# Third hop: the sum made transposed, its border columns kept on chip; gram stage: GpSimd's gathers and scatters by turns

## The edit

In the third hop the operands of the sum's matmul change places: the gathered rows are the stationary operand, in two halves of 128 columns, and `mw` moves, so that the sum comes out transposed and is copied straight into `xT`; the two transposes of a tile's sum go, and so does the tile `h`. The first and last column of each transposed sum are kept in SBUF (`ends`), in place of two small stores of each tile to DRAM and their reload; at the end they are turned back for the border sum. In the gram stage GpSimd issues a gather and a scatter by turns, and SyncE's stores of the gathered rows are spread over all groups.

```diff
--- before.py
+++ after.py
...
-        shop = [sb(f"shop{k}", [H2, 2, F]) for k in (1, 2, 3)]
+        shop = [sb(f"shop{k}", [H2, 2, F]) for k in (1, 2)]
...
-                            while kept < ET - OWN_RANK and kept < 2 * g - 4:
+                            while kept < ET - OWN_RANK and kept * GROUPS < (ET - OWN_RANK) * g - 6 * GROUPS:
...
                     @block.gpsimd
                     def _(pool):
...
-                        for u in range(ET - OWN_RANK):
-                            if u >= R7:
-                                pool.wait_ge(own_put[u % R7], 16 * (u // R7))
-                            pool.indirect_dma_start(xo[:, u % R7, :], None, d["x"], bass.IndirectOffsetOnAxis(ap=dstJ[:, OWN_RANK + u:OWN_RANK + u + 1], axis=0),
-                                                    bounds_check=node_top, oob_is_err=False).then_inc(own_got[u % R7], 16)
-                        run_beside(pool, records, 0, REC_GRAM)
+                        records.begin(pool)
+                        for u in range(REC_GRAM):
+                            if u < ET - OWN_RANK:
+                                if u >= R7:
+                                    pool.wait_ge(own_put[u % R7], 16 * (u // R7))
+                                pool.indirect_dma_start(xo[:, u % R7, :], None, d["x"], bass.IndirectOffsetOnAxis(ap=dstJ[:, OWN_RANK + u:OWN_RANK + u + 1], axis=0),
+                                                        bounds_check=node_top, oob_is_err=False).then_inc(own_got[u % R7], 16)
+                            records.pool(pool, u)
...
                     @block.scalar
...
                 def tmp(name, shape, dt=F32):
...
-                xs, h = tmp("xs", [P, R7, ZW if k == 1 else F]), tmp("h", [P, R7, F])
+                xs = tmp("xs", [P, R7, ZW if k == 1 else F])
...
-                fr, lr = tmp("fr", [H2, 2, F]), tmp("lr", [H2, 2, F])
+                fr = tmp("fr", [H2, 2, F])
+                if k < 3:
+                    h, lr = tmp("h", [P, R7, F]), tmp("lr", [H2, 2, F])
...
+                    ends = tmp("ends", [P, 2, 2, ET])
+                    ends_done, s_flip, s_flipped = s("ends"), s("s_flip"), s("s_flipped")
...
-                            def boundary(u):
-                                sp.wait_ge(h_ready, u + 1)
-                                sp.dma_start(edges[0, u:u + 1, 0:F], h[0:1, u % R7, :]).then_inc(stored[u % R7], 16)
-                                sp.dma_start(edges[1, u:u + 1, 0:F], h[P - 1:P, u % R7, :]).then_inc(stored[u % R7], 16)
-
...
-                                if u >= 3:
-                                    boundary(u - 3)
-                            for u in range(ET - 3, ET):
-                                boundary(u)
-                            for r in range(R7):
-                                sp.wait_ge(stored[r], 32 * n7)
-                            for x, t in ((0, fr), (1, lr)):
-                                sp.dma_start(t[:], edges[x, :, 0:F].rearrange("(h p) f -> p h f", h=2)).then_inc(s_in, 16)
...
                     @block.scalar
                     def _(act):
...
                         def evacuate(u):
...
-                            if u >= R7:
-                                act.wait_ge(stored[u % R7], (32 if k == 3 else 16) * (u // R7))
-                                if k == 3:
-                                    act.wait_ge(tb_done, u - R7 + 1)
-                            nc.scalar.activation(h[:, u % R7, :], ps[u % RING][:], ACT.Copy).then_inc(h_ready, 1)
+                            if k < 3:
+                                if u >= R7:
+                                    act.wait_ge(stored[u % R7], 16 * (u // R7))
+                                nc.scalar.activation(h[:, u % R7, :], ps[u % RING][:], ACT.Copy).then_inc(h_ready, 1)
+                            else:
+                                if u >= RING:
+                                    act.wait_ge(mm_done, u - 3)
+                                    act.wait_ge(ends_done, u - 3)
+                                nc.scalar.activation(xT[:, u % RING, 6:8, :], ps[u % RING][:].rearrange("p (c j) -> p c j", c=2), ACT.Copy).then_inc(h_ready, 1)
...
                         def turned(u):
...
-                            nc.scalar.activation(xT[:, u % RING, 4:8, :], pT[1][:], ACT.Copy).then_inc(xb_ready, 1)
+                            nc.scalar.activation(xT[:, u % RING, 4:6, :], pT[1][:, 0:2, :], ACT.Copy).then_inc(xb_ready, 1)
...
                         def norm(u):
...
+                            pe.wait_ge(h_ready, u + 1)
...
-                                pe.transpose(pT[1][:, c, :], ins[:, u % RING, 1, P * c:P * c + P], ident[:])
-                            pe.wait_ge(h_ready, u + 1)
-                            for c in range(2):
-                                last = pe.transpose(pT[1][:, 2 + c, :], h[:, u % R7, P * c:P * c + P], ident[:])
+                                last = pe.transpose(pT[1][:, c, :], ins[:, u % RING, 1, P * c:P * c + P], ident[:])
...
-                            pe.matmul(ps[r][:], mw[:, r, :], xs[:, u % R7, 0:F], start=True, stop=True).then_inc(ps_ready, 1)
+                            if k < 3:
+                                pe.matmul(ps[r][:], mw[:, r, :], xs[:, u % R7, 0:F], start=True, stop=True).then_inc(ps_ready, 1)
+                            else:
+                                for c in range(2):
+                                    last = pe.matmul(ps[r][:, P * c:P * c + P], xs[:, u % R7, P * c:P * c + P], mw[:, r, :], start=True, stop=True)
+                                last.then_inc(ps_ready, 1)
...
-                        pe.wait_ge(s_in, 32)
-                        for x in range(2):
-                            for c in range(2):
-                                last = pe.matmul(ps[x][0:H2, :], laterh[:, c, H2 * x:H2 * x + H2], fr[:, c, :], start=(c == 0), stop=(c == 1))
-                        last.then_inc(s_sum, 1)
-                        if k == 3:
+                        if k < 3:
+                            pe.wait_ge(s_in, 32)
+                            for x in range(2):
+                                for c in range(2):
+                                    last = pe.matmul(ps[x][0:H2, :], laterh[:, c, H2 * x:H2 * x + H2], fr[:, c, :], start=(c == 0), stop=(c == 1))
+                            last.then_inc(s_sum, 1)
+                        else:
+                            pe.wait_ge(ends_done, ET)
+                            for x in range(2):
+                                for c in range(2):
+                                    last = pe.transpose(ps[x][0:H2, P * c:P * c + P], ends[:, c, 0, H2 * x:H2 * x + H2], ident[:])
+                            last.then_inc(s_flip, 1)
+                            pe.wait_ge(s_flipped, 2)
+                            for x in range(2):
+                                for c in range(2):
+                                    for b in range(2):
+                                        last = pe.matmul(ps[2 + x][:, P * c:P * c + H2], fr[:, b, P * c:P * c + P], laterh[:, b, H2 * x:H2 * x + H2], start=(b == 0), stop=(b == 1))
+                            last.then_inc(s_sum, 1)
...
-                                if x == 0:
-                                    pe.wait_ge(s_h, 2)
-                                else:
+                                if x == 1:
...
-                                for c in range(8):
+                                for c in range(6):
...
+                                pe.wait_ge(s_h, 2)
...
                         def add(u):
...
+
+                        def keep_ends(u):
+                            dve.wait_ge(h_ready, u + 1)
+                            v.tensor_copy(ends[:, :, :, u], xT[:, u % RING, 6:8, 0:P:P - 1]).then_inc(ends_done, 1)
...
                         def sums(u):
...
+                                if u >= 1:
+                                    keep_ends(u - 1)
...
+                            keep_ends(ET - 1)
...
-                        dve.wait_ge(s_sum, 1)
-                        for x in range(2):
-                            v.tensor_tensor(shop[k - 1][:, x, :], ps[x][0:H2, :], lr[:, x, :], ALU.add).then_inc(s_h, 1)
+                        if k < 3:
+                            dve.wait_ge(s_sum, 1)
+                            for x in range(2):
+                                v.tensor_tensor(shop[k - 1][:, x, :], ps[x][0:H2, :], lr[:, x, :], ALU.add).then_inc(s_h, 1)
...
+                            dve.wait_ge(s_flip, 1)
+                            for x in range(2):
+                                v.tensor_copy(fr[:, x, :], ps[x][0:H2, :]).then_inc(s_flipped, 1)
+                            dve.wait_ge(s_sum, 1)
+                            for x in range(2):
+                                v.tensor_tensor(sT[:, x, 6:8, :], ps[2 + x][:].rearrange("p (c j) -> p c j", c=2)[:, :, 0:H2],
```

(4 more changed lines are left out.)

## The program it belongs to

```python
x = layernorm(x + gnn(x, edge_index, ...))        # 3 x (h @ W, gather, scale, segment_sum, batch norm)
def spmm(v):
    return segment_sum(edge_weight[:, None] * v[src], dst, num_segments=n)
hops = [h1 := spmm(x), h2 := spmm(h1), h3 := spmm(h2)]
out = layernorm(x + einsum('nik,iok->no', stack([x, h1, h2, h3], 2), weight))
```

## Where the time went without the edit

| what | value |
|---|---|
| time, median of 3 runs | 4698.55 us (4698.47 to 4700.15) |
| the profiled execution: its own time, its span | 4712.13 us, 4710.2 us |
| TensorE matmul busy | 3725.2 us (79%) |
| VectorE, ScalarE, GpSimd busy | 2390.7 (51%), 1971.9 (42%), 2398.7 us (51%) |
| bytes moved by DMA | 910.16 MB, mean 193 GB/s |
| TensorE in the chain that ended last | 21% of the span, 15% of it the products of the third hop |

### One profiled run, no edit

The page is one execution under the profiler, slowest core; times in us unless marked ns, Lnnn a source line. Parts: engine busy times, 40 slices in busy tenths (PEclk is TensorE's granted clock), DMA queues, the critical chain, the costliest instruction groups (busy, mean ns, idle before and its releaser), DMA issues. The chain is left out here.

```text
span 4710.2 us, 77141 instructions
## 1 busy us (share of the span) xinstructions
PE 3725.2 (79%) x17758; PEld 2883.2 (61%) x17758; DVE 2390.7 (51%) x11049; ACT 1971.9 (42%) x5298; POOL 2398.7 (51%) x2373
## 2 busy tenths in 40 slices
PE   3777667758766766776599998888799799999998
PEld 2233456646645645555377776666577588888887
DVE  4888400035533344554477776666577434443343
ACT  0055344424423422222066665666577433333332
POOL 0775445766567747677200001545455366666664
PEclk9899899979979978787699999999899899999999
DMA  3035899869868865555188887999688433333332
GB/s 121 12 45 131 266 395 386 273 179 270 254 159 215 244 176 169 150 166 158 52 275 284 283 280 250 270 267 272 194 253 249 147 115 114 113 116 115 114 114 83
DMA packets 634369, 910.16 MB, mean 193 GB/s; under 512 B 117761, under 2 KB 508336, under 8 KB 634026
## 3 DMA queue, kind: packets, MB, share of 16 engines
q1 hardware_dynamic: 524266, 682.21, 45.9%
q0 software_dynamic: 107424, 223.06, 17.7%
q10 hardware_dynamic: 2352, 1.21, 0.1%
HBM read 602.81 MB, written 349.88 MB: 202 GB/s over the span
## 5 line engine op out<-in xcount | busy, mean ns | idle before, releaser
L1915 PE MATMUL h_pz<-l1w,h_xT 128*128 128x256 f32 x3136 | 723.8, 384 | 1.5 <-issue 1.5
L1215 PE MATMUL a_ps<-a_xs,a_mw 128*128 128x257 f32 x1176 | 448.7, 469 | 337.0 <-issue 150.4
L1915 PEld LDWEIGHTS h_pz<-l1w,h_xT 128*128 128x128 f32 x3136 | 580.0, 190 | 86.6 <-issue 1.9
L1778 POOL DMA_INDIRECT h_xs<-z_rows,other x196 | 195.7, 998 | 808.0 <-DVE h_xs L1985 630.0
L745 PEld LDWEIGHTS a_pg<-a_ty 128*128 128x128 f32 x2352 | 508.0, 217 | 102.0 <-ACT a_ty L922 3.8
L745 PE MATMUL a_pg<-a_ty 128*128 128x260 f32 (+1 forms) x2352 | 557.3, 364 | 3.0 <-ACT a_ty L922 3.0
L1778 POOL DMA_INDIRECT h_xs<-hop,idxh x392 | 397.1, 1013 | 218.0 <-PE h_ps L1934 138.3
L829 POOL DMA_INDIRECT a_xs<-l_rows,idx x392 | 404.2, 1031 | 153.5 <-issue 103.6
L1215 PEld LDWEIGHTS a_ps<-a_xs,a_mw 128*128 128x128 f32 x1176 | 205.5, 218 | 409.0 <-issue 191.2
L1491 PE MATMUL z_pz<-hmap,z_xT 128*128 128x256 f32 x1568 | 418.6, 390 | 23.8 <-ACT z_xT L1541 22.1
L1700 PE MATMUL n_pz<-l1w,n_zT 128*128 128x256 f32 x1568 | 406.6, 382 | 0.0
(11 more groups left out here) (461 smaller groups left out, 7975.8 us busy)
## 6 DMA issues: line engine op xcount, KB each, us to landing
g_xr<-in_xw SPq DMA_DIRECT2D x98, 556.0 KB
l_rows<-g_xr SPq DMA_DIRECT2D x98, 556.0 KB
l_rows<-a_ty SPq DMA_DIRECT2D x392, 139.0 KB
z_hin<-l_rows SPq DMA_DIRECT2D x98, 556.0 KB
z_rows<-z_o SPq DMA_DIRECT2D x98, 520.0 KB
a_xd<-l_rows SPq DMA_DIRECT2D x392, 128.5 KB
z_xin<-in_x SPq DMA_DIRECT2D x98, 512.0 KB
n_zin<-z_rows SPq DMA_DIRECT2D x392, 128.0 KB
```

The source lines that it names most:

```text
L1215: pe.matmul(ps[u % NPS][:, 0:W1], mw[:, u % RING, :], xs[:, r, 0:W1], start=True, stop=True).then_inc(ps_ready, 1)
L1778: pool.indirect_dma_start(xs[:, r, :], None, table_of, bass.IndirectOffsetOnAxis(ap=idx[:, u:u + 1], axis=0), bounds_check=top, oob_is_err ...
L1915: last = pe.matmul(pz[u % 2][:], xT[:, r, c, :], kept_w[c // 2][:, c % 2, :], start=(c == 0), stop=(c == 7))
```

## Forecast, written ahead of the run

The prediction took DMA, then GpSimd's scatter tail, to bound the gram stage and TensorE the third hop. It summed 4698.5 - 30 (gram stage) - 33 (third hop) + 3 (border sum) = 4638 us, range 4615 to 4668.

## Measured

The edit saved 1.7% of the run time.

The changed kernel takes 4620.14 us (median of 4, 4617.74 to 4623.06) against 4699.35 us for the kernel before on the same chip: ratio 0.9827, 95% interval 0.981 to 0.9844, which is 73 to 89 us faster. The profiled execution of the kernel before was 13 us above the median of its timed ones, so the two traces lie 89 us apart (spans 4710.2 and 4621.3 us) and the medians 79.

What follows compares the result with a forecast made beforehand.

Steps and rivals of the forecast that it cites:

- The gram stage: Gram stage: DMA bounds the stream; alternating gathers and scatters removes most of GpSimd's 40 us scatter tail, gaining 30 us.
- The feared case: Gram stage: SyncE's ordered queue waits for gathers, 88 us over 98 groups; about 4750 us, chance of slower 0.05.
- The third hop: Third hop: two transposes go (0.22 us), the sum takes 0.48 us for 0.43; net 0.17 us a tile, 33 us.
- TensorE never rests (200.00 of 200 us) at full clock, with the other engines far below: Third hop: TensorE taken as the limit, so VectorE's small copies and ScalarE's shorter copy lie off the path.
- The tail: Kernel's end: border sum's 16 narrow instructions behind a trip to VectorE and back, 0.17 us each, some 3 us more.
- The other half of the feared case: Third hop, same slower case of about 4750 us: the narrow matmuls eat the gain from the dropped transposes.

## Review

### Why the prediction was right, and one term of it too small

The change made the kernel 79 us faster, 4699 to 4620 us, where 61 us were predicted (4638 us, range 4615 to 4668). Two thirds of it come from the third hop, where a tile fell from 4.86 to 4.56 us (60 us over 196 tiles), and one third from the gram stage. With the third hop changed alone the kernel was 58 us faster (50 to 65), with the gram stage alone 29 us (21 to 37).

**The gram stage was right.** The prediction said that DMA bounds the stream, that GpSimd's scatters form a tail of 40 us behind it, and that by turns the stream ends where it did and the stage a few microseconds behind it, for 30 us. The stream from first to last product stayed at 391 us, the idle time before the next stage went from 39.9 to 11.1 us, and the stage became 28.4 us shorter. That DMA is what bounds the stream fits its unchanged length at a DMA share of 1.01 in both kernels, but no run tested it alone. The feared case, that SyncE's ordered queue would wait for gathers and slow the groups, did not come up. (Its price of 4750 us, for groups that take 0.9 us more and a hop that gains nothing, is 10 us below the sum of its own terms: 4698.5 + 88 - 30 + 3 = 4759.5.)

**The third hop had the right sign and half the size**: 33 us predicted, 60 measured. The step that failed is "TensorE never rests (200.00 of 200 us) at full clock, with the other engines far below". From this followed that only TensorE's own instructions count, and that ScalarE's shorter copy lies off the path. What TensorE's instructions gave was near enough: two transposes less, 0.22 us; the sum's four narrow instructions took 0.447 us (0.11 each, predicted 0.12) in place of 0.434; together 0.205 us a tile, 40 us, where 0.17 and 33 us were reckoned.

The other 0.10 us a tile, 20 us, was a wait of the products for ScalarE's copy, which the busy share hides. Before, ScalarE copied four transposed blocks (512 columns, 0.60 us) in one instruction; the copy ended at 4660.78 us in one tile, and the products' first weight load started at 4660.85, 0.03 us ahead of its matmul; over all tiles the medians are 0.07 us from copy to load and 0.03 us of lead. After the change the sum no longer passes through this copy, the copy has 256 columns and 0.38 us, ends 0.20 us before the load, and the load starts 0.11 us ahead of its matmul. Runs showed it both ways. When in the kernel before ScalarE copied half and VectorE the other half, counted on a semaphore that TensorE already waited for, with all matmuls and transposes kept and one of four PSUM tiles of the sum given up, the kernel was 17 us faster (10 to 24) and the usual tile went from 4.862 to 4.763 us. With the changed kernel's copy made 0.28 us later by a useless copy ahead of it, the tile went from 4.557 to 4.705 us and the kernel became 25 us slower. With a delay of 0.10 us nothing changed, since the wait now ends 0.12 us sooner than it has to.

Why the profile looked solid: a record of TensorE is longer than the distance to the next start (a transpose is recorded as 0.27 us long, and the next instruction starts 0.11 us after it), so a late start leaves no gap, and the ends are modelled. The first product instruction was recorded as starting 0.026 us late and then took 0.291 us to the next start in place of 0.216; that is the 0.10. The Trainium skill says it of the tool (Perfetto Trace Analysis, Tensor Engine Instruction): the end that the profiler reports for TensorE is estimated from the size of the instruction, not observed. This case agrees: the changed kernel has the same TensorE instructions with and without the 0.28 us of delay on its copy, and gets through 1109 of them in 200 us with it and 1143 without, yet both traces show TensorE busy for 200.00 us.

**The tail is not settled.** For the border sum's trip to VectorE and back and its 16 narrow instructions 3 us were predicted, and from the last tile's products to the end the two traces differ by 2.8 us. But while TensorE still had work, its granted clock was a mix of its two levels (2.4 and 1.2 GHz) and not the same one, 0.82 in the mean before and 0.77 after. In two runs whose granted clock stayed at 1.00 until TensorE was done, one with the old tail and one with the new, the stretch took 27.0 and 28.2 us: 1.2 us more. So the agreement with 3 us is in part luck; the term is small beside the 79 us.

The other half of the feared case, that the narrow matmuls would eat the transposes' gain, did not come either: with 128 columns their instructions start 0.112 us apart, half of the 0.216 us with 256, although the loads are recorded as 0.19 us long.

### What to carry to other kernels

A busy share of 100% on TensorE is no proof that it waits for nothing: compare the starts of its instructions, look whether the weight load of a group starts well ahead of its matmul (0.11 us here) or hard on it (0.03 us), and see which copy ended just before. Then price what a change does to that copy as well as what it does to TensorE's instructions. When splitting a copy over two engines, count both on a semaphore that is already waited for: here, with one more wait instruction between the copies and the products, the split gave 7 us (2 to 12) in place of 17 (10 to 24).

### What the runs showed of the hardware

- A weight load that comes late costs its delay, and most of that shows behind it: where the products waited, the load started 0.105 us after the last transpose (0.002 where nothing was waited for) and 0.03 us ahead of its matmul; the matmul was recorded as only 0.026 us late, and the first product lasted 0.075 us longer to the next start (0.291 against 0.216). The Trainium skill (TensorE: Matmul & The Clock Gate, Step-by-step: what each phase is for) says that weight loads are pulled ahead so that they run beside the matmuls before them; the trace agrees where nothing is waited for, with a lead of 0.11 us.
- Two wait instructions in TensorE's queue behind the copy's end were recorded as 0.05 us long and 0.11 us apart, and with one more of them than in the kernel before the load followed the copy's end by 0.23 us in place of 0.07.
- Two ScalarE copies from PSUM in a row overlap in the records by 0.10 us: after one of 0.21 us the next started 0.11 us later, after one of 0.38 us 0.28 us later. A delay made of such a copy is shorter than the copy is recorded.
